# Passed channels moved in pairs of images, in whole rows of 12,544 bytes

## What was changed

The passed channels of two images travel as one transfer of 128 rows of 12,544 bytes: channel i of image o of the pair is in lane 2i + o. Three tiles as large as an image's take the place of six half as large, so the memory on chip is the same. ScalarE still adds to 128 x 1,568 elements at a time, in the same steps: half n % 2 of the rows of pair n // 2, both images at once. The store follows the second half. The loads have a new table, by pair; at the start two pairs are loaded where it was four images.

```diff
@@ -35,10 +35,10 @@
 HPIX = HROWS * SIDE
 MAIN_SLOTS = 8
 HIGH_SLOTS = 2
-PASS_SLOTS = 6
+PAIR_SLOTS = 3
 AHEAD = 3
 AHEAD_AT_START = 5
-PASS_AT_START = 4
+PAIRS_AT_START = 2
 WARM_UP = 24
 WARM_GAP = 8
 FILL = 12
@@ -110,10 +110,10 @@
 
 
 
-PASS_LOADS = {1: (4, 5), 2: (6,), 3: (7, 8), 4: (9,), 5: (10,), 7: (11,), 8: (12,), 10: (13,), 11: (14,),
-    13: (15,), 15: (16,), 16: (17,), 18: (18,), 19: (19,), 21: (20,), 23: (21,), 24: (22,), 26: (23,),
-    27: (24,), 28: (25,), 29: (26, 27), 30: (28, 29), 31: (30, 31)}
-PASS_ADDS = {1: (0, 1), 2: (2, 3), 3: (4, 5, 6), 4: (7,), 5: (8,), 6: (9,), 7: (10,), 9: (11,), 10: (12,),
+
+PAIR_LOADS = {1: (2,), 2: (3,), 3: (4,), 5: (5,), 8: (6,), 11: (7,), 15: (8,), 18: (9,), 21: (10,),
+    24: (11,), 27: (12,), 29: (13,), 30: (14,), 31: (15,)}
+HALF_ADDS = {1: (0, 1), 2: (2, 3), 3: (4, 5, 6), 4: (7,), 5: (8,), 6: (9,), 7: (10,), 9: (11,), 10: (12,),
     12: (13,), 13: (14,), 15: (15,), 17: (16,), 18: (17,), 20: (18,), 21: (19,), 23: (20,), 25: (21,),
     26: (22,), 28: (23,), 29: (24,), 30: (25,), 31: (26, 27), 32: (28, 29), 33: (30, 31)}
 
@@ -135,7 +135,7 @@
 
         main = [sb(f"main{s}", [P, PIX], fp32) for s in range(MAIN_SLOTS)]
         high_tile = [sb(f"high{s}", [P, PIX], fp32) for s in range(HIGH_SLOTS)]
-        pass_tile = [sb(f"pass{s}", [P, HPIX], fp32) for s in range(PASS_SLOTS)]
+        pair_tile = [sb(f"pair{s}", [P, PIX], fp32) for s in range(PAIR_SLOTS)]
 
         upper = [sb(f"upper{k}", [P, VROWS * SIDE], fp16) for k in (1, 2)]
         lower = [sb(f"lower{k}", [P, VROWS * SIDE], fp16) for k in (1, 2)]
@@ -178,8 +178,8 @@
         mix_in = [sem(f"mix_in{s}") for s in range(MAIN_SLOTS)]
         main_out = [sem(f"main_out{s}") for s in range(MAIN_SLOTS)]
         high_out = [sem(f"high_out{s}") for s in range(HIGH_SLOTS)]
-        pass_in = [sem(f"pass_in{s}") for s in range(PASS_SLOTS)]
-        pass_out = [sem(f"pass_out{s}") for s in range(PASS_SLOTS)]
+        pair_in = [sem(f"pair_in{s}") for s in range(PAIR_SLOTS)]
+        pair_out = [sem(f"pair_out{s}") for s in range(PAIR_SLOTS)]
         s_lanes0 = sem("s_lanes0")
         s_lanes = sem("s_lanes")
         upper_ready = [sem(f"upper_ready{k}") for k in (1, 2)]
@@ -222,13 +222,13 @@
                 src = x[bass.ds(image(it, c), 1), 0:P, :].rearrange("o (a i) q -> (o i) a q", a=2)
                 sp.dma_start(main[slot][:, :], src).then_inc(act_in[slot], 16)
 
-            def load_pass(n):
-                slot, turn = n % PASS_SLOTS, n // PASS_SLOTS
+            def load_pair(n):
+                slot, turn = n % PAIR_SLOTS, n // PAIR_SLOTS
                 if turn:
 
-                    sp.wait_ge(pass_out[slot], turn * 16)
-                src = x[n:n + 1, P + HALF:2 * P, :].rearrange("o i (h q) -> (o i h) q", h=2)
-                sp.dma_start(pass_tile[slot][:, :], src).then_inc(pass_in[slot], 16)
+                    sp.wait_ge(pair_out[slot], turn * 16)
+                src = x[2 * n:2 * n + 2, P + HALF:2 * P, :].rearrange("o i q -> i o q")
+                sp.dma_start(pair_tile[slot][:, :], src).then_inc(pair_in[slot], 16)
 
             def load_mix(it, c):
                 slot, turn = main_slot(it, c)
@@ -247,16 +247,16 @@
             sp.dma_start(raw_w[1], w2).then_inc(s_w[1], 16)
             for c in range(2, AHEAD_AT_START):
                 load_act(0, c, reused=False)
-                load_pass(c - 2)
-            load_pass(PASS_AT_START - 1)
+                if c - 2 < PAIRS_AT_START:
+                    load_pair(c - 2)
 
             it = 0
             for c in range(IMAGES + 1):
                 leaving = image(it, c - 1)
                 if leaving is not None:
                     load_mix(it, c - 1)
-                for n in PASS_LOADS.get(c, ()):
-                    load_pass(n)
+                for n in PAIR_LOADS.get(c, ()):
+                    load_pair(n)
                 ahead = c + AHEAD_AT_START - 1 if c < MAIN_SLOTS - AHEAD else c + AHEAD
                 if image(it, ahead) is not None and c > 0 and not (c < MAIN_SLOTS - AHEAD and ahead >= MAIN_SLOTS):
                     if ahead == MAIN_SLOTS - 1:
@@ -267,8 +267,8 @@
 
             for s in range(HIGH_SLOTS):
                 sp.wait_ge(high_out[s], 16 * (IMAGES // HIGH_SLOTS))
-            for s in range(PASS_SLOTS):
-                sp.wait_ge(pass_out[s], 16 * len(range(s, IMAGES, PASS_SLOTS)))
+            for s in range(PAIR_SLOTS):
+                sp.wait_ge(pair_out[s], 16 * len(range(s, IMAGES // 2, PAIR_SLOTS)))
             for s in range(MAIN_SLOTS):
 
                 sp.wait_ge(main_out[s], 16 * (IMAGES // MAIN_SLOTS + in_halves(IMAGES - MAIN_SLOTS + s)))
@@ -574,11 +574,11 @@
                     round_low(1, last, reused=True)
                 if now is not None:
                     round_low(0, now, reused=not isinstance(now, int) or now > 0)
-                for n in PASS_ADDS.get(c, ()):
-                    slot, turn = n % PASS_SLOTS, n // PASS_SLOTS
-                    act_engine.wait_ge(pass_in[slot], turn * 16 + 16)
-                    nc.scalar.activation(pass_tile[slot][:, :], pass_tile[slot][:, :], ACT.Identity,
-                                         bias=pass_add).then_inc(pass_added, 1)
+                for n in HALF_ADDS.get(c, ()):
+                    slot, turn = n // 2 % PAIR_SLOTS, n // 2 // PAIR_SLOTS
+                    act_engine.wait_ge(pair_in[slot], turn * 16 + 16)
+                    half = rows(pair_tile[slot], n % 2 * HROWS, HROWS)
+                    nc.scalar.activation(half, half, ACT.Identity, bias=pass_add).then_inc(pass_added, 1)
                 done = image(it, c - 4)
                 if done is not None and not in_halves(done):
                     if isinstance(done, int) and done == IMAGES - 3:
@@ -637,9 +637,9 @@
                 dst = out[n:n + 1, :, 1, :].rearrange("o i q -> (o i) q")
                 pool.dma_start(dst, high_tile[slot][1::2, :]).then_inc(high_out[slot], 16)
 
-            def store_pass(n, slot):
-                dst = out[n:n + 1, :, 3, :].rearrange("o i (h q) -> (o i) h q", h=2)
-                pool.dma_start(dst, pass_tile[slot][:, :]).then_inc(pass_out[slot], 16)
+            def store_pair(n, slot):
+                dst = out[2 * n:2 * n + 2, :, 3, :].rearrange("o i q -> i o q")
+                pool.dma_start(dst, pair_tile[slot][:, :]).then_inc(pair_out[slot], 16)
 
 
             def clip_upper(n):
@@ -665,9 +665,10 @@
                 if 3 <= c < IMAGES - 1:
                     pool.wait_ge(packed_ready[0], c + 2)
                     clip_lower(c - 3)
-                for n in PASS_ADDS.get(c, ()):
-                    pool.wait_ge(pass_added, n + 1)
-                    store_pass(n, n % PASS_SLOTS)
+                for n in HALF_ADDS.get(c, ()):
+                    if n % 2:
+                        pool.wait_ge(pass_added, n + 1)
+                        store_pair(n // 2, n // 2 % PAIR_SLOTS)
 
 
 def kernel(x, L0_conv_w1, L0_conv_w2, L0_conv_bn1_gamma, L0_conv_bn1_beta, L0_conv_bn1_mean, L0_conv_bn1_var,
```

## The computation

```python
P = 128
x_act, x_idle = x[:, :P], x[:, P:]
out = bn(bconv3x3(x_act, w1), bn1_gamma, bn1_beta, bn1_mean, bn1_var)   # signs of x and of w, conv, batch norm
out = hardtanh(out + x_act)
x_idle = x_idle + move0_bias[None, :, None, None]
out = channel_shuffle(concatenate([out, x_idle], axis=1))               # channels of the two parts alternate
x_act2, x_idle2 = out[:, :P], out[:, P:]
out = bn(bconv3x3(x_act2, w2), bn2_gamma, bn2_beta, bn2_mean, bn2_var)
out = hardtanh(out + x_act2)
x_idle2 = x_idle2 + move1_bias[None, :, None, None]
out = channel_shuffle(concatenate([out, x_idle2], axis=1))
```

## The kernel as it stood

| | us |
|---|---|
| time, median of 3 runs (lowest, highest) | 503.41 (503.06, 505.84) |
| profiled execution, its own time | 501.85 |
| its span in the profile | 500.1 |
| TensorE matmul busy | 460.5 |
| VectorE busy | 450.2 |
| ScalarE busy | 422.1 |
| GpSimd busy | 134.6 |
| read from, written to memory | 103.95 MB, 102.76 MB |

### One profiled run, no edit

One profiled execution on the slowest core, in us unless ns is written; L12 is line 12 of the kernel. 1 busy time (PEld: TensorE's weight loads), 2 busy tenths in 40 slices (PEclk: granted clock), 3 DMA queues, 4 the chain that ended last, 5 costly groups with the idle time before them and its releaser, 6 DMA issues. The chain is left out here.

```text
span 500.1 us, 6751 instructions
## 1 busy us (share of the span) xinstructions
PE 460.5 (92%) x2628; PEld 254.5 (51%) x2628; DVE 450.2 (90%) x361; ACT 422.1 (84%) x227; POOL 134.6 (27%) x131
## 2 busy tenths in 40 slices
PE   5979799999999999999999999999999999999570
PEld 2445355555555555555555555555555555555330
DVE  4758789999989999999999999999999999899474
ACT  2488969999798989979889989989899989888954
POOL 1011042333322322233332322233332233134220
PEclk9999899999999999999999999999999999999977
DMA  7999999999999999999999999999999999999997
GB/s 304 424 422 424 427 424 428 414 389 408 431 429 420 407 405 409 418 429 378 433 425 399 424 429 389 431 424 425 420 407 427 426 411 427 425 425 425 428 427 323
DMA packets 24428, 206.84 MB, mean 414 GB/s; under 512 B 3296, under 2 KB 3296, under 8 KB 12512
## 3 DMA queue, kind: packets, MB, share of 16 engines
q1 hardware_dynamic: 12352, 103.95, 50.9%
q0 software_dynamic: 7168, 51.38, 24.5%
q10 hardware_dynamic: 4896, 51.38, 24.3%
HBM read 103.95 MB, written 102.76 MB: 413 GB/s over the span
## 5 line engine op out<-in xcount | busy, mean ns | idle before, releaser
L454 PE MATMUL conv<-packed,signs 128*128 128x392 f16 x2304 | 413.1, 335 | 21.6 <-DVE packed L316 11.4
L454 PEld LDWEIGHTS conv<-packed,signs 128*128 128x128 f16 x2304 | 222.5, 98 | 201.5 <-issue 37.3
L633 POOL TENSOR_SCALAR main<-main,t 128x1568 f32<-128x1568 f32 x58 | 94.9, 1636 | 285.0 <-DVE packed L316 279.3
L331 DVE SCALAR_TENSOR_TENSOR main<-conv,t,main 128x1568 f32<-128x1568 f32 x64 | 118.2, 1848 | 5.7 <-PE conv L464 5.2
L323 DVE SCALAR_TENSOR_TENSOR main<-low_conv,t,main 128x1568 f32<-128x1568 f16 x64 | 117.9, 1843 | 4.0 <-ACT low_conv L526 4.0
L526 ACT ACTIVATE low_conv<-conv 128x1568 f16<-128x1568 f32 x64 | 94.1, 1470 | 28.0 <-PE conv L454 27.8
L568 ACT ACTIVATE high<-main,t 128x3136 f32<-128x3136 f32 x32 | 93.1, 2908 | 15.3 <-DVE main L338 15.3
L590 ACT ACTIVATE main<-main,t 128x3136 f32<-128x3136 f32 x30 | 87.0, 2900 | 2.9 <-DVE main L338 2.2
L316 DVE TENSOR_TENSOR packed<-upper,lower 128x1680 f16<-128x1680 f16 x64 | 66.2, 1034 | 7.6 <-issue 0.9
L338 DVE TENSOR_SCALAR main<-main,t 128x3136 f32<-128x3136 f32 (+1 forms) x37 | 67.6, 1828 | 1.4
L534 ACT ACTIVATE upper<-main,t 128x1624 f16<-128x1624 f32 x31 | 50.9, 1641 | 19.3 <-DMA main<-x 18.9
(11 more groups left out here) (43 smaller groups left out, 20.5 us busy)
## 6 DMA issues: line engine op xcount, KB each, us to landing
main<-x SPq DMA_DIRECT2D x31, 1568.0 KB, 13.2
out<-main ACTq DMA_DIRECT2D x30, 1568.0 KB, 12.6
pass<-x SPq DMA_DIRECT2D x32, 784.0 KB, 13.1
main<-x SPq DMA_DIRECT2D x32, 784.0 KB, 10.1
out<-high POOLq DMA_DIRECT2D x32, 784.0 KB, 8.6
out<-pass POOLq DMA_DIRECT2D x32, 784.0 KB, 11.6
out<-main ACTq DMA_DIRECT2D x4, 784.0 KB, 5.2
main<-w SPq DMA_DIRECT2D x2, 576.0 KB, 8.5
```

The costliest lines, as they stand in the source:

```text
L331: nc.vector.scalar_tensor_tensor(out=x_up, in0=bank_view(buffers(k, n)[0]), scalar=gain[:, k:k + 1], in1=x_up, op0=ALU.mult, op1=ALU.add). ...
L454: ins = nc.tensor.matmul(conv[b][:, chunk * BANK:chunk * BANK + CHUNK], signs[k][:, tap * P:(tap + 1) * P], window[:, :, 0:SIDE], start=(t ...
L633: return nc.gpsimd.tensor_scalar(part, part, high[:, 1:2], low[:, 1:2], ALU.min, ALU.max)
```

## Measured

The kernel now needs 2.3% more time.

The change made the kernel slower: 515.37 us (median of 4 runs, 511.79 to 518.61) against 503.6 us (503.06 to 505.84). The ratio is 1.0232, with a 95% interval of 1.0195 to 1.0269. The profiled execution is the longest of the four, 518.61 us with a span of 516.8 us, so the profiles differ by more (16.7 us of span) than the medians (11.8 us).

The account below looks back on a forecast made before the run. The prediction took transfers and VectorE to bound the kernel together. From 503.4 us it took 3 us for fewer packets and added 1 us net for lumps and later reloads: 501.0 us, range 494 to 508.

Parts of the forecast that it names:

- the limits: Whole kernel: transfers (414 GB/s on average) and VectorE (busy 193.4 of 200 us in the middle) bound it together.
- some of that is absorbed, because the engines stay full meanwhile; I put it at 1 us net: Image loads behind 1,568 KB pairs and early reloads wait longer; full DMA engines absorb part, leaving 1 us net loss.
- the cost of the lumps: Load queue and early reloads: pairs taking 3.7 us instead of 1.9 delay images, tiles come free later; 1 us net.
- the strongest counter-case: Middle's eleven pair steps: lumps delay the image behind in most, 0.6 us each, 507 us; slower by over 0.5% had 0.28.
- 3 us from fewer packets: Queues 0 and 1: about 4,600 of 24,428 packets go, 2 us at 7 ns each plus 1 us from queue 1.
- The price of 57 ns a packet: Queue 1, 39.2 us a MB against 37.8: if packets alone were to blame, 8 us gain; only 1 us taken.
- the later reuse of a tile: Early reloads: a tile is free only when both halves are added and 1,568 KB stored, so waits exceed 4.4 us.

## Looking back

### Why the prediction was wrong

**The outcome and its cause.** The kernel went from 503.6 to 515.4 us because the passed channels' traffic comes at other times and in lumps: two images' worth at once, then two or three steps with none. With the lanes of the change kept, but each load and store split in two halves issued in the steps of the kernel before, and each half of a tile free by itself, it took 503.9 us, 0.9992 of the kernel before. With the same kind of half transfers issued back to back in the steps of the change the four runs took 509.9 to 521.0 us. Loads in pairs alone cost 1.7%; stores in pairs alone, with a tile free only as a pair, 1.5%. The size of a lump is not all of it. With no transfer of passed channels above 784 KB and the loads in their old steps, but adds one or two steps later, stores two or three, and a tile free only as a pair, the kernel still took 1.6% more (510.8 us).

**Right: the limits.** The prediction held that the transfers and VectorE bound the kernel together, and that VectorE has no slack in the middle. The profile after agrees: the same 450 us of VectorE work, and nearly the whole 16.7 us of the span lost between step 9 and step 31 (325.4 us against 308.8). One reading in it was off: what VectorE waits for are the 64 channels that complete a tile, not the images.

**Wrong: "some of that is absorbed, because the engines stay full meanwhile; I put it at 1 us net".** This is the step that failed: the cost of the lumps, put at 1 us. The kernel lost about 12 us, so the term was about 12 us with the packets worth nothing, and 15 with the 3 us forecast for them. "The engines stay full meanwhile" holds only at first. The bytes of a step show why. Without passed channels a step moves 4,704 KB, 4.8 MB: an image in, 64 channels in, a tile and the high channels out. At 430 GB/s, close to the fullest slices, that takes 11.2 us of the 13.8 of an undisturbed step. One image's passed channels add 1.9 us in each direction. The kernel before spread them so that a step with both had at most 14.9 us of transfers and the neighbours could make up for it. A pair adds 3.7 us in each direction, and in steps 15, 18 and 21 a pair's load and store came together: 8.0 MB, 18.7 us. Around one of them the transfers ran at 429 GB/s for 24 us and still an image landed 19.6 us after its issue. ScalarE waited 5.8 us, and the next store stood behind that wait. For the next 6 us the two store queues took 5% of the DMA engines' time, and the rate fell to 316 GB/s. That is what the prediction overlooked: a stalled step issues no stores that could fill the engines, so the capacity is lost. From 240 to 440 us the mean rate was 397 GB/s against 420.

The Trainium skill, page "Perfetto Trace Analysis", section "Engine Utilization" (under "Roofline"), puts the bound of a single core's sixteen DMA engines at about 435 GB/s in all. The traces agree: the fullest slices show 433 GB/s before and 432 after.

**Wrong: the size of the strongest counter-case.** It named the right steps, those behind a pair load, but gave most of them 0.6 us each, 507 us in all, and put it down to the load queue alone. (507 is the sum for six of its eleven steps; with all eleven it would be 510.) The steps behind the seven pair loads of the middle took 13.9 to 17.9 us where 13.8 to 14.4 was usual. The queue's order wasn't the point either. With the image ahead of the pair in the queue the wait for images fell from 32.5 to 9.8 us, the wait for the 64 channels stayed at 25.7 us (27.1), and the kernel took 522.0 us. With three stores moved out of the steps of pair loads it took 510.5 us, with six 511.3: collisions of load and store are some 5 us of the 12.

**Not borne out: 3 us from fewer packets.** The packets went from 24,428 to 19,819 as reckoned, and no run shows a gain clear of the scatter. Spread in the same steps, transfers of 12,544-byte rows took 509.1 us (506.5 to 511.0) and those of 6,272-byte rows 510.8 (509.6 to 514.3). In pairs it was 511.8 to 518.6 us against 509.9 to 521.0, which says nothing either way. So one or two microseconds stay possible. The price of 57 ns a packet that the prediction took from the slower read queue, and mostly discounted, finds no support: that queue took 39.2 us of engine time a MB before, and after the change, with 2,304 packets fewer, 40.9.

The Trainium skill, page "Perfetto Trace Analysis", section "DMA Optimizations", recommends larger transfers and finds a significant overhead below 2 KB. That fits these numbers: the rows of before, with 6,272 bytes, were already above it, and merging them left the best rate where it was (433 and 432 GB/s).

**Right, and harmless in this kernel: the later reuse of a tile.** Loads of passed channels did wait longer at the start for a free tile, 11.5 us in the first 100 against 2.2, and step 9 began no later (142.3 us against 143.2). In a relative of it the reuse does cost. With small spread transfers, later stores and a tile free only as a pair, the last load of passed channels waited 7.4 us for its tile and VectorE then 10.1 us for the last 64 channels; with each half free by itself, and stored earlier, it was 1.9 and 4.4. In the profile with three pair stores moved it was 6.6 and 8.4 too, against 2.2 and 5.1 in the kernel after.

**What stays open.** Why pair transfers still cost 7 us with their loads and stores kept apart was not divided further: lateness behind each lump and the thin steps between were not separated. The spread small rows with later adds and stores lose some 4 us behind step 31 (52.3 us against 48.2), where the tile comes late. The rest of their 6 us was not divided among the adds, the stores and the tile's release. And as they lose about as much without lumps as either kind of lump costs alone, no run tells how much of the 12 us is the lumps' size and how much is only their changed place.

### What to carry to other kernels

Where transfers and an engine are both near their limit, count the bytes of each step against what the DMA engines move in that step's compute time. Optional traffic is best handed out in pieces that fit the gap of a single step (here 2.6 us, and a piece of 784 KB takes 1.9 at 430 GB/s), with a load and a store of it kept apart. Release a buffer in pieces as small: in one kernel here the last load of the queue waited 7.4 us for one released whole. Fewer, larger transfers showed no gain here, with rows of 6,272 bytes to begin with, and they coarsen that filling.

### What the runs showed of the hardware

- A DMA share of 1.01 stood beside 429 GB/s with loads and stores under way and, a moment later, beside 316 GB/s with almost only loads (95.9% of the time in the load queue). For whether the engines are used up, read the rate.
- Placing two images' channels alternately into 128 lanes costs nothing that these runs show (503.9 us against 504.5).
- In this kernel the order of a queue is a matter of microseconds: one exchange of two neighbouring loads in the steps from 8 on took it from 515.4 to 522.0 us.
